# A hybrid network of eight layers: VectorE's order in KDA, the inputs of the LRU layer, the RWKV loop

**Profile.** One profiled execution on the slowest core, in us unless ns is written; L12 is line 12 of the kernel. 1 busy time (PEld: TensorE's weight loads), 2 busy tenths in 40 slices (PEclk: granted clock), 3 DMA queues, 4 the chain that ended last, 5 costly groups with the idle time before them and its releaser, 6 DMA issues. The chain is left out here.

```text
span 6863.6 us, 126199 instructions
## 1 busy us (share of the span) xinstructions
PE 5751.4 (84%) x52984; PEld 3788.2 (55%) x52984; DVE 3134.7 (46%) x4540; ACT 2847.8 (41%) x5154; POOL 2271.5 (33%) x1583
## 2 busy tenths in 40 slices
PE   6887798854798868888888888888899998889999
PEld 4666466543466535566566656665544446664444
DVE  4545433322432336665666666666521226654111
ACT  2232333433433445555555555555521126664111
POOL 4444100000100026666666666666522220001222
PEclk8899788877788879999999999999999998889999
DMA  0000000000000000000000000000021110002111
GB/s 26 3 2 27 5 0 0 14 0 1 29 0 0 2 21 15 23 16 16 17 21 16 16 18 20 16 15 23 8 100 40 34 38 0 0 0 85 42 41 46
DMA packets 60570, 136.55 MB, mean 20 GB/s; under 512 B 11638, under 2 KB 24054, under 8 KB 58842
## 3 DMA queue, kind: packets, MB, share of 16 engines
q1 hardware_dynamic: 60122, 129.79, 5.8%
HBM read 127.26 MB, written 2.50 MB: 19 GB/s over the span
## 5 line engine op out<-in xcount | busy, mean ns | idle before, releaser
L569 PE MATMUL ps<-moe_xn_all,moe_w 128*128 128x512 f32 x1792 | 810.5, 595 | 0.0
L682 DVE TENSOR_TENSOR moe_h<-moe_silu,ps 128x512 f32<-128x512 f32 x224 | 154.1, 688 | 936.0 <-ACT moe_silu L624 928.9
L569 PEld LDWEIGHTS ps<-moe_xn_all,moe_w 128*128 128x128 f32 x1792 | 341.2, 191 | 424.0 <-issue 423.4
L1686 POOL TENSOR_TENSOR kda_g<-kda_g,kda_f 128x512 f32<-128x512 f32 x225 | 423.7, 1883 | 410.8 <-DVE kda_rows L1678 404.1
L624 ACT ACTIVATE moe_silu<-ps 128x512 f32<-128x512 f32 x224 | 133.8, 597 | 986.5 <-PE ps L569 986.4
L1509 DVE SCALAR_TENSOR_TENSOR kda_cv<-kda_pre,kda_w_front,kda_cv 128x1024 f32<-128x1024 f32 x297 | 541.0, 1830 | 1.4
L525 POOL TENSOR_TENSOR moe_h<-moe_h,moe_cb 128x512 f32<-128x512 f32 x176 | 233.9, 1329 | 696.1 <-DVE moe_h L682 696.1
L579 PE MATMUL ps<-moe_h,moe_w 128*128 128x512 f32 x896 | 420.3, 592 | 0.0
L1397 PE MATMUL ps<-kda_xn_all,kda_w_front 128*128 128x512 f32 x808 | 374.1, 606 | 24.6 <-DMA kda_w_front<-in_Kw 22.2
L1707 POOL TENSOR_TENSOR kda_cols<-kda_col,kda_g 128x512 f32<-128x512 f32 x192 | 347.9, 1812 | 0.0
L1678 POOL TENSOR_TENSOR kda_rows<-kda_q,kda_f 128x512 f32<-128x512 f32 x225 | 306.7, 1363 | 87.1 <-POOL kda_f L1687 50.5
(11 more groups left out here) (506 smaller groups left out, 12679.7 us busy)
## 6 DMA issues: line engine op xcount, KB each, us to landing
kda_col<-kda_beta SPq DMA_DIRECT2D x34, 512.0 KB, 4.1
moe_w<-in_Mw SPq DMA_DIRECT2D x6, 2816.0 KB, 20.0
moe_cb<-kda_beta SPq DMA_DIRECT2D x64, 256.0 KB, 3.2
kda_w_front<-in_Kw SPq DMA_DIRECT2D x34, 455.0 KB, 4.8
moe_cb<-kda_beta SPq DMA_DIRECT2D x32, 224.0 KB, 3.0
kda_w_out<-in_Kw SPq DMA_DIRECT2D x32, 192.5 KB, 4.7
moe_cb<-kda_beta SPq DMA_DIRECT2D x32, 192.0 KB, 2.8
moe_cb<-kda_beta SPq DMA_DIRECT2D x32, 160.0 KB, 2.7
```

The costliest lines, as they stand in the source:

```text
L569: last = nc.tensor.matmul(ps_gu[u % 2][r], w13[:, k, i, r], n.xn[:, k, cols(c)], start=k == 0, stop=k == KD - 1)
L1686: step(nc.gpsimd.tensor_tensor(halves(decay_g[:], h, 0), halves(decay_g[:], h, 0), second_total, ALU.mult))
```

**Timings so far.**

- median of 3 runs: 6865.66 us (6860.45 to 6871.99)
- profiled execution: time, span: 6865.6 us, 6863.6 us
- busy, share of the span: PE 84%, PEld 55%, DVE 46%, ACT 41%, POOL 33%
- mean granted TensorE clock: 0.892 of full speed
- LRU output product: first and last start: 1395.4 and 1710.4 us, 8 bodies
- KDA, update of T (L1940) x320: busy 121.0 us, idle before it 370.6 us, ended by PE L1771
- KDA, taps (L1509) x297: busy 541.0 us, 1830 ns each, idle before them 1.4 us

**Reference program.**

```python
# RWKV: one state per head, token by token (v_first, vector lerps and low-rank parts left out)
S = S * wt + (S @ at) bt^T + vt kt^T ;  yt = S @ rt
# LRU
left = gelu(x @ Wl + bl)
u = conv4(x @ Wr + br) + conv_b
r, i = sigmoid(u @ Wa + ba), sigmoid(u @ Wi + bi)
log_a = -8 * softplus(-lam) * r
h_t = exp(log_a) * h_{t-1} + sqrt(max(1 - exp(2 * log_a), 1e-12)) * (i * u)
out = (left * h) @ Wo + bo
# KDA: 16 heads of 128 channels
q, k, v = silu(conv4(x @ Wq)), silu(conv4(x @ Wk)), silu(conv4(x @ Wv))     # q, k then l2-normalised
g = -exp(A_log) * log1p(exp(clip(x @ Wfa @ Wfb + dt_bias, -20, 20)))
S = S * exp(g_t);  S = S + (b_t k_t) (v_t - k_t S)^T;  o_t = S^T q_t
out = (rmsnorm(o) * norm_w * sigmoid(x @ Wga @ Wgb)) @ Wo
```

**Patch.** In KDA, four of VectorE's instructions move in its order. In LRU, the projections, their copies and the convolution for the following sequence are made within the body of the present one, and a block ahead of the loop makes those of the first; the normalised input gets 256 columns of zeros at its end, which the last body projects. In RWKV the loop over sequences is written out by Python.

```diff
@@ -263,7 +263,8 @@
         rg, ig = s.sb("rg", [P, HT, SEQ]), s.sb("ig", [P, HT, SEQ])
         av, a2 = s.sb("av", [P, HT, SEQ]), s.sb("a2", [P, HT, SEQ])
         beta, hs = s.sb("beta", [P, HT, SEQ]), s.sb("hs", [P, HT, SEQ])
-        n = ln_setup(s)
+        xn_all = s.sb("xn_all", [P, KD, TOKENS + SEQ])
+        n = ln_setup(s, xn=xn_all)
         m = s.names("weights_in lam_step rin_ready rin_in_sb left_ready left_in_sb u_ready gates_ready "
                     "gates_in_sb decay_ready one_minus beta_ready hs_ready out_ready x_done act_step "
                     "dve_step")
@@ -307,6 +308,7 @@
                 ln_dve(nc, g, n, dve)
                 step = Chain(dve, m.dve_step)
                 step(nc.vector.memset(rbuf[:], 0.0))
+                step(nc.vector.memset(xn_all[:, :, TOKENS:], 0.0))
                 dve.wait_ge(m.weights_in, 16 * LOADS)
                 step(nc.vector.tensor_scalar(lt[:, 3], vec[:, 5], -1.0, 0.0, ALU.mult, ALU.max))
                 dve.wait_ge(m.lam_step, 1)
@@ -321,23 +323,70 @@
                 step(nc.vector.tensor_scalar(decay_c[:, 1], lt[:, 4], 8.0, None, ALU.mult))
         s.barrier()
 
+        def project(ps, w, cols, done):
+            for t in range(HT):
+                for k in range(KD):
+                    last = nc.tensor.matmul(ps[:, t], w[:, k, t * P:(t + 1) * P], xn_all[:, k, cols], start=k == 0,
+                                            stop=k == KD - 1)
+            last.then_inc(done, 1)
+
+        def conv_in(act, ps):
+
+            act.wait_ge(m.rin_ready, 1)
+            for t in range(HT):
+                last = nc.scalar.activation(rbuf[:, t, CONV - 1:], ps[:, t], ACT.Identity, bias=vec[:, 1, t:t + 1])
+            last.then_inc(m.rin_in_sb, 1)
+
+        def gelu(act):
+            act.wait_ge(m.left_ready, 1)
+            for t in range(HT):
+                last = nc.scalar.activation(left[:, t], ps_left[:, t], ACT.Gelu_apprx_tanh, bias=vec[:, 0, t:t + 1])
+            last.then_inc(m.left_in_sb, 1)
+            act.wait_ge(m.left_in_sb, 1)
+
+        def conv(dve, step, t):
+
+            dve.wait_ge(m.rin_in_sb, 1)
+            step(nc.vector.tensor_scalar(u[:, t], rbuf[:, t, 0:SEQ], vec[:, 6, t:t + 1], vec[:, 2, t:t + 1], ALU.mult,
+                                         ALU.add))
+            for j in range(1, CONV):
+                step(nc.vector.scalar_tensor_tensor(u[:, t], rbuf[:, t, j:j + SEQ], vec[:, 6 + j, t:t + 1], u[:, t],
+                                                    ALU.mult, ALU.add))
+
+        with nc.Block() as block:
+            first = slice(0, SEQ)
+
+            @block.tensor
+            def _(pe):
+                project(ps_rin, wr, first, m.rin_ready)
+                project(ps_left, wl, first, m.left_ready)
+
+            @block.scalar
+            def _(act):
+                conv_in(act, ps_rin)
+                gelu(act)
+
+            @block.vector
+            def _(dve):
+                step = Chain(dve, m.dve_step)
+                for t in range(HT):
+                    conv(dve, step, t)
+        s.barrier()
+
         with nc.Fori(0, BATCH) as b:
+            following = bass.ds(b * SEQ + SEQ, SEQ)
             with nc.Block() as block:
                 @block.tensor
                 def _(pe):
-                    for ps, w, done in ((ps_rin, wr, m.rin_ready), (ps_left, wl, m.left_ready)):
-                        for t in range(HT):
-                            for k in range(KD):
-                                last = nc.tensor.matmul(ps[:, t], w[:, k, t * P:(t + 1) * P], n.xn[:, k, seq_cols(b)],
-                                                        start=k == 0, stop=k == KD - 1)
-                        last.then_inc(done, 1)
-                    pe.wait_ge(m.u_ready, 1)
                     for ps, w in ((ps_ag, wa), (ps_ig, wi)):
                         for t in range(HT):
                             for k in range(HT):
                                 last = nc.tensor.matmul(ps[:, t], w[:, k, t * P:(t + 1) * P], u[:, k],
                                                         start=k == 0, stop=k == HT - 1)
                         last.then_inc(m.gates_ready, 1)
+                    pe.wait_ge(m.gates_in_sb, 1)
+                    project(ps_ag, wr, following, m.rin_ready)
+                    project(ps_left, wl, following, m.left_ready)
                     pe.wait_ge(m.hs_ready, 1)
                     for t in range(KD):
                         for k in range(HT):
@@ -347,16 +396,6 @@
 
                 @block.scalar
                 def _(act):
-                    act.wait_ge(m.rin_ready, 1)
-                    for t in range(HT):
-                        last = nc.scalar.activation(rbuf[:, t, CONV - 1:], ps_rin[:, t], ACT.Identity,
-                                                    bias=vec[:, 1, t:t + 1])
-                    last.then_inc(m.rin_in_sb, 1)
-                    act.wait_ge(m.left_ready, 1)
-                    for t in range(HT):
-                        last = nc.scalar.activation(left[:, t], ps_left[:, t], ACT.Gelu_apprx_tanh,
-                                                    bias=vec[:, 0, t:t + 1])
-                    last.then_inc(m.left_in_sb, 1)
                     for i, (ps, dst) in enumerate(((ps_ag, rg), (ps_ig, ig))):
                         act.wait_ge(m.gates_ready, i + 1)
                         for t in range(HT):
@@ -368,6 +407,7 @@
                     for t in range(HT):
                         last = nc.scalar.activation(a2[:, t], rg[:, t], ACT.Tanh, scale=decay_c[:, 1, t:t + 1])
                     own(last)
+                    conv_in(act, ps_ag)
 
                     own(nc.scalar.activation(beta[:], a2[:], ACT.Ln, bias=1.0))
                     nc.scalar.activation(beta[:], beta[:], ACT.Exp, scale=-1.0).then_inc(m.decay_ready, 1)
@@ -376,29 +416,19 @@
                     last.then_inc(m.decay_ready, 1)
                     act.wait_ge(m.one_minus, 1)
                     nc.scalar.activation(beta[:], a2[:], ACT.Sqrt).then_inc(m.beta_ready, 1)
+                    act.wait_ge(m.hs_ready, 1)
+                    gelu(act)
 
                 @block.vector
                 def _(dve):
                     step = Chain(dve, m.dve_step)
-                    dve.wait_ge(m.rin_in_sb, 1)
-                    for t in range(HT):
-                        step(nc.vector.tensor_scalar(u[:, t], rbuf[:, t, 0:SEQ], vec[:, 6, t:t + 1],
-                                                     vec[:, 2, t:t + 1], ALU.mult, ALU.add))
-                        for j in range(1, CONV):
-                            ins = nc.vector.scalar_tensor_tensor(u[:, t], rbuf[:, t, j:j + SEQ],
-                                                                 vec[:, 6 + j, t:t + 1], u[:, t],
-                                                                 ALU.mult, ALU.add)
-                            if (t, j) == (HT - 1, CONV - 1):
-                                ins.then_inc(m.u_ready, 1)
-                            else:
-                                step(ins)
-                    dve.wait_ge(m.u_ready, 1)
                     dve.wait_ge(m.gates_in_sb, 2)
                     step(nc.vector.tensor_tensor(ig[:], ig[:], u[:], ALU.mult))
+                    conv(dve, step, 0)
                     dve.wait_ge(m.decay_ready, 1)
-
                     step(nc.vector.scalar_tensor_tensor(a2[:], a2[:], 2.0, beta[:], ALU.mult, ALU.mult))
                     nc.vector.tensor_scalar(a2[:], a2[:], 1e-12, None, ALU.max).then_inc(m.one_minus, 1)
+                    conv(dve, step, 1)
                     dve.wait_ge(m.beta_ready, 1)
                     step(nc.vector.tensor_tensor(ig[:], ig[:], beta[:], ALU.mult))
                     dve.wait_ge(m.decay_ready, 2)
@@ -406,8 +436,8 @@
                         ins = nc.vector.tensor_tensor_scan(hs[:, t], av[:, t], ig[:, t], 0.0, ALU.mult,
                                                            ALU.add)
                     step(ins)
-                    dve.wait_ge(m.left_in_sb, 1)
                     nc.vector.tensor_tensor(hs[:], hs[:], left[:], ALU.mult).then_inc(m.hs_ready, 1)
+                    conv(dve, step, 2)
                     dve.wait_ge(m.out_ready, 1)
                     for k in range(KD):
                         xs = g.x_all[:, k, seq_cols(b)]
@@ -1948,13 +1978,13 @@
             masks(0)
             dve.wait_ge(n.lt_ready, 1)
             nc.vector.tensor_tensor(t[:, :, 1], lt[:, 0], ident, ALU.add).then_inc(n.t_ready, 1)
-            f.tap(0, 1)
             dve.wait_ge(n.x_ready, 1)
             nc.vector.tensor_tensor(t[:, :, 0], ps_x, ident, ALU.add).then_inc(n.t_ready, 2)
+            tail.inner(0)
             f.clip()
-            tail.inner(0)
             masks(1)
             a_rows(2)
+            f.tap(0, 1)
             f.tap(0, 2)
             f.tap(1, 0)
             dve.wait_ge(n.t_ready, 3)
@@ -1964,14 +1994,14 @@
             masks(2)
             a_rows(3)
```

(6 more changed lines are left out.)

**Forecast.** The prediction took chains, engines waiting for each other in turn, as the bound, with no engine full. Savings of 62 us (LRU), 74 (KDA) and 4 (RWKV) from 6865.66 gave 6726 us, range 6670 to 6790.

**Effect.** Run time went down by 3.2%.

The changed kernel takes 6645.8 us (median of 4 runs, 6639.16 to 6649.57) against 6868.82 us before (4 runs, 6860.45 to 6876.93). The ratio is 0.9678, 95% interval 0.9657 to 0.9699: 223 us faster, where 140 us were forecast.

A forecast was written before the change was run, and what follows sets the result against it.

The forecast's parts named there:

- The forecast's split of KDA: KDA, 32 blocks: second tap behind level-1 mask about 1.6 us, level-4 moves about 1 us; 2.3 us per block counted, 74 us.
- idle times of 0.69 and 1.75 us on VectorE: KDA up to the level-2 mask: VectorE's own work is unchanged, but this idling can absorb the moved second tap (2.29 us).
- The step that failed for the later moves: KDA level-4 mask: two taps take 4.48 us, one leaves, and the level's other waits can give about 1 us.
- a forecast of 80: LRU: starting with the gates takes 11.8 us from each of 8 chains, 94 us; block ahead and seam cost about 14.
- The addition of 2.2 us per body: LRU: ScalarE's wait for the new projection and three copies ahead of the logarithm stay on the chain, 18 us in all.
- the carrying over of a seam: RWKV: from the rolled LRU loop's 3.01 us seam, barrier staying, 0.5 us saved for each of 8 bodies, 4 us.
- The forecast's way to a slower kernel: KDA: three taps at 2.3 us instead of 1.74, early third convolution waiting; each block grows 3 us, ending at 6900 us.

**Why the prediction was wrong in size.**

The forecast was 6726 us (6670 to 6790), the result 6645.8 us. All three edits shorten their layers, as forecast, but each by more: KDA by 110 us instead of 74, LRU by 71 instead of 62, RWKV by 28 instead of 4. Of the 83 us missed these are 36, 9 and 24; the rest lies in layers that were not edited and in the spread of the runs.

**The main cause of the gain is the place of one convolution tap ahead of KDA's level-4 mask.** KDA's triangular solve goes by levels, and at each of them TensorE computes scores and needs them masked by VectorE before it goes on with that level. Before, two taps of 4.48 us in all stood ahead of that mask, and TensorE, done with its scores, waited 2.52 us for the mask. With the two taps of the third convolution each moved one place forward, so that one tap instead of two stands there, and all else as before, the kernel took 6756.9 us against 6865.8 us: 109 us, half of the whole gain and all of KDA's. KDA has 32 blocks, so it is 3.4 us per block. Some 2.0 us are the mask itself, which starts 36.7 us into the block instead of 38.7. The other 1.4 us are TensorE's clock: behind the wait of 2.5 us the granted clock of the next 3.6 us was 0.55, mostly 1.2 GHz, and behind the shortened wait of 0.5 us it stayed at 2.4 GHz. With the old order and TensorE merely kept busy by computing those scores a second time, the wait was 1.6 us, the clock stayed up and the kernel was 46.5 us faster, close to 32 blocks x 1.4 us.

**The forecast's split of KDA was the wrong way round.** It put 1.6 us per block on the moves ahead of the level-1 mask and about 1 us on the later ones, and took 2.3 us for both. The later ones measured 3.4 us, the early ones nothing beside them; that 74 us came as near to 110 as it did is luck. It said that idle times of 0.69 and 1.75 us on VectorE could absorb the moved tap. They were not slack enough: three taps in a row took 5.71 us where the two had taken 3.48, and the next one 2.07 us instead of 1.53. Of the time that the tap left ahead of the level-1 mask, 1.31 us went into VectorE's new waits for TensorE, and the copy of TensorE's first products came 0.6 us later in the block (5.9 us instead of 5.3). The level-1 mask gained 0.4 us, and the level-2 mask stood at 22.8 us into the block in both kernels. Those moves alone made the kernel 69 us slower (6934.9 us), although nothing was lost up to the level-4 mask: in the trace of that kernel, 50 us longer than before, in 16 of the 32 blocks the lower clock behind that mask lasted 10.2 us instead of 3.4. Why it did stays open. With the later moves in place that fall of the clock does not occur, so beside them the early moves cost and give nothing: KDA gains 110 us in the full change and 109 us without them.

The step that failed for the later moves, about 1 us forecast and 3.4 us measured, is that their price was read from VectorE's list alone. Whether TensorE was waiting, and at what clock it went on, stands in TensorE's rows of the same stretch, and these were not read.

**LRU: right in mechanism, one term too large.** Starting the bodies with the gates saves what was said: from the first projection to the first gate product took 11.8 us in each of 8 bodies before, and 13.4 us once after, in the block ahead of the loop; that is 81 us against a forecast of 80. The addition of 2.2 us per body, 18 us in all, for copies that ScalarE now makes inside the body measured 1.5 us: 0.27 us of waiting for the projection and 1.20 us of copies. From the first gate product to the output product all bodies together took 12 us more than before, six us less than forecast: 24.6 us each before (1459.56 to 1484.12), 25.4 us in the first four after (1374.72 to 1400.09) and 26.7 us in the last four (1577.26 to 1603.97). The bodies differ by the first gate products, 5.8 and 7.1 us against 6.66 before, at granted clocks of 0.70, 0.56 and 0.62. The rest of the 9 us missed lies in pieces of 0.7 to 1.4 us. This layer was not run alone; its part is read from the two traces, and the four other kernels, which leave LRU as it was, take 376.9 us for it in every trace, as the kernel before does, against 305.9 us.

**RWKV: the step that failed is the carrying over of a seam.** The forecast took the rolled LRU loop's seam of 3 us, barrier included, as the price of any loop, and allowed 0.5 us per body. At the rolled RWKV loop TensorE stood 6.2 to 7.5 us, made two products and stood 2.4 to 3.0 us again. Written out, it stood 2.7 to 4.3 us, once. With two sequences per pass the long stand came only at the three jumps, the other four seams were short, and the kernel gained 17.5 us, near 4/7 of 28. The Trainium skill, "Runtime: NRT & Kernel Launch", section "Instruction fetch mechanics", says that a taken branch whose target is not in the present window of instruction pages makes the engine wait for a fetch. The traces agree: in all ten jumps, seven of the rolled loop and three of the loop with two sequences per pass, two 16 KB transfers of instructions ran, and each of the two stands ended 1.3 to 1.6 us after one of them had landed. At the seams without a jump no such transfer landed before TensorE went on. The LRU loop jumps back too, and in a body there no instructions were transferred at all: its seam could not show this price. The records do not name the engine for which the instructions were; that the stands wait for them is read from these times.

The seam became 7.2 us shorter (from the gated output to the next body's first copy, 16.9 to 9.7 us), but only 3.8 us of it reached the end of a body, because the bodies themselves became 3.4 us longer. During the long stand GpSimd ran ahead; behind a short seam its waits for TensorE's scores are gone, and TensorE's clock is lower, 0.92 instead of 0.98 with two sequences per pass. Which of the two carries the 3.4 us was not tried.

**The forecast's way to a slower kernel** (taps beside busy GpSimd at 2.3 us each, the third convolution waiting for its projection) did not come: two of the three taps in a row did take 2.2 to 2.3 us, but the first took 1.27, 1.9 us each on average, and the early tap of the third convolution delayed no update.

**What to carry to other kernels.**

When an engine's work is moved within its order, look at each place for who waits for it: a move ahead of an instruction on which nobody waits gives nothing, and one ahead of the mask for which TensorE stands gives its time and possibly a clock that does not fall. A wait on TensorE is worth more than its length when the products behind it run at half the clock, so read the granted clock of the stretch behind the wait. A loop's seam is read at that loop, by TensorE's first products behind the jump and by the instruction queue in the DMA list; the small LRU body, for which nothing was loaded, said nothing on the large RWKV body.

**What the runs showed that was not expected.**

- More work made the kernel faster: 32 more TensorE products in each of 32 blocks, in a wait of 2.5 us, gave 46.5 us.
- Two edits that each move instructions within one engine's order do not add: 69 us slower and 109 us faster alone, 110 us faster together, since the loss of the first lies in a fall of the clock that the second prevents. The first alone splits its blocks in two kinds, 16 with a fall of 3.4 us and 16 with one of 10.2 us.
- Behind a jump back of the RWKV loop TensorE makes two products and then stands a second time, 2.4 to 3.0 us, with nothing to wait for but, by the DMA records, a second transfer of instructions. KDA's loop, which was not written out, shows the first stand alone: at its seven jumps TensorE stands 7.5 to 8.5 us instead of 3.9 at the other seams, and the period of its blocks is about 74 to 76 us before and 79 to 80 us where the loop jumps, and about 71.5 and 75 us after.
